# Warming matmuls taken out of the inner steps of a kernel's second layer

**Trace summary.** How to read it: one execution, slowest core, us unless ns; L and a number is a source line. 1 busy time by engine, 2 the same in 40 slices (tenths; PEclk the granted TensorE clock), 3 DMA queues, 4 the chain that set the end, 5 groups by cost and what they waited for, 6 DMA issues and landing times.

```text
span 1150.2 us, 18952 instructions
## 1 busy us (share of the span) xinstructions
PE 1099.7 (96%) x5862; PEld 938.8 (82%) x5863; DVE 889.8 (77%) x1703; ACT 590.2 (51%) x1092; POOL 214.9 (19%) x200
## 2 busy tenths in 40 slices
PE   5999999999999999999989899988999999999995
PEld 4788888888888888888868889978788888888884
DVE  6599899998989989899887998968367666466461
ACT  3677667677766667666644322232154534344330
POOL 2411100111101111001103223122123233132231
PEclk9999999999999999999998979988999999999998
DMA  6211011110111110111012200073355656366211
GB/s 229 92 47 38 10 46 46 46 46 3 43 46 46 46 45 2 44 46 46 1 68 89 74 1 0 1 292 136 126 187 171 230 179 211 96 216 203 70 32 17
DMA packets 20245, 96.73 MB, mean 84 GB/s; under 512 B 4256, under 2 KB 4272, under 8 KB 13040
## 3 DMA queue, kind: packets, MB, share of 16 engines
q1 hardware_dynamic: 15152, 86.54, 21.0%
q0 software_dynamic: 5056, 9.72, 4.4%
HBM read 87.85 MB, written 9.18 MB: 84 GB/s over the span
## 4 chain that ended last, share of the span: by engine, by line
PE 80%; DVE 11%; ACT 3%; issue 3%; DMA 1%; DVEq 0%; POOL 0%; ACTq 0%; SPq 0%; POOLq 0%
PE proj L1302 11%; PE proj L1303 10%; PE proj L1304 10%; PE turn L1419 3%; PE gate L1302 3%; PE up L1304 3%; PE gate L1303 3%; PE up L1302 3%; PE gate L1304 3%; PE up L1303 3%; PE y_ps L1303 3%; PE y_ps L1304 3%; PE y_ps L1302 3%; PE mix L1363 3%; PE score L1409 2%
## 5 line engine op out<-in xcount | busy, mean ns | idle before, releaser
L831 DVE TENSOR_TENSOR w_lo<-w_raw,w_hi 128x2048 fp32r<-128x2048 f32 x48 | 108.4, 2290 | 46.1 <-ACT w_hi L765 26.5
L414 POOL TENSOR_TENSOR qbd_lo<-qT,qbd_hi 32x256 fp32r<-32x256 f32 x64 | 47.8, 747 | 477.1 <-PE score L1410 454.3
L672 ACT ACTIVATE keys<-proj 64x512 fp32r<-64x512 f32 x128 | 75.9, 593 | 103.5 <-PE proj L1304 101.8
L765 ACT ACTIVATE w_hi<-w_raw 128x2048 fp32r<-128x2048 f32 x48 | 90.1, 1910 | 51.3 <-PE y_ps L1304 32.4
L800 ACT ACTIVATE gate_tanh<-gate 128x512 f32<-128x512 f32 x38 | 22.7, 598 | 162.0 <-PE up L1304 162.0
L1302 PE MATMUL proj<-ctx_hi,wk_hi 128*128 128x512 f32 x256 | 101.8, 397 | 1.9 <-issue 0.8
L1302 PE MATMUL proj<-wv_hi,ctx_hi 128*128 128x512 f32 x256 | 103.0, 402 | 0.0
L1303 PE MATMUL proj<-wv_lo,ctx_hi 128*128 128x512 f32 x256 | 100.5, 393 | 0.0
L1304 PE MATMUL proj<-wv_hi,ctx_lo 128*128 128x512 f32 x256 | 100.3, 392 | 0.0
L1303 PE MATMUL proj<-ctx_lo,wk_hi 128*128 128x512 f32 x256 | 100.1, 391 | 0.0
L1304 PE MATMUL proj<-ctx_hi,wk_lo 128*128 128x512 f32 x256 | 100.0, 391 | 0.0
(11 more groups left out here) (263 smaller groups left out, 2857.3 us busy)
## 6 DMA issues: line engine op xcount, KB each, us to landing
w_raw<-in_gate_up SPq DMA_DIRECT2D x16, 2048.0 KB, 8.0
ctx_raw<-in_ctxT SPq DMA_DIRECT2D x16, 1024.0 KB, 4.8
w_raw<-in_down SPq DMA_DIRECT2D x16, 1024.0 KB, 6.4
mask_raw<-in_mask SPq DMA_DIRECT2D x32, 128.0 KB, 2.5
l_raw<-in_wk SPq DMA_DIRECT2D x2, 1024.0 KB, 6.0
normed_rows<-xn SPq DMA_DIRECT2D x8, 256.0 KB, 9.0
out<-resid SPq DMA_DIRECT2D x8, 256.0 KB, 9.1
resid<-in_x SPq DMA_DIRECT2D x2, 512.0 KB, 3.7
```

Source lines behind the costliest of these rows:

```text
L672: nc.scalar.activation(keys[own, j, half, :], proj[u % 2][own, :], ACT.Copy).then_inc(kv_hi, 1)
L765: nc.scalar.activation(hi, raw, ACT.Copy).then_inc(piece_hi[n], 1)
L831: return nc.vector.tensor_tensor(out_lo, whole, hi.bitcast(F32), ALU.subtract)
```

**Starting point.**

| | before |
|---|---|
| median of 3 runs | 1148.2 us (1146.28 to 1150.23) |
| profiled execution, its own time | 1151.95 us |
| its span in the trace | 1150.2 us |
| TensorE matmul (PE) busy | 1099.7 us, 96% |
| TensorE weight load (PEld) busy | 938.8 us, 82% |
| VectorE (DVE) busy | 889.8 us, 77% |
| ScalarE (ACT) busy | 590.2 us, 51% |
| GpSimd (POOL) busy | 214.9 us, 19% |
| mean granted TensorE clock | 0.98 |

**Task.**

```python
def _L0_attn_ref(x, Wq1, bq1, Wk1, bk1, Wk2, bk2, Wproj, bproj):
    V = x
    K = jnp.exp(_linear(x, Wk1, bk1))
    K_cum = jnp.cumsum(K, axis=1) + 1e-06
    S = jnp.cumsum(K * V, axis=1) / K_cum
    Q = jax.nn.sigmoid(_linear(x, Wq1, bq1))
    O_ar = S * Q
    E = concat([zero, V[:, 1:, :] - O_ar[:, :-1, :]])
    K2 = _ma_k_activation(_linear(concat([zero, x[:, :-1, :]]), Wk2, bk2))
    S2 = jnp.cumsum(K2 * E, axis=1)
    Q2 = concat([zero, _ma_q_activation(Q)[:, :-1, :]])
    return _linear(O_ar + S2 * Q2, Wproj, bproj)

x = x + _L0_xattn_ref(_layernorm(x), ctx, ctx, mask, ...)   # layer 1
x = x + _L0_attn_ref(_layernorm(x), ...)                    # layer 2
x = x + _L0_ffn_ref(_layernorm(x), ...)                     # layer 3: 8 experts, 2 for each token
```

**Patch.** The warming matmuls, and the waits that stood only ahead of them, are taken out of steps 1 to 3 ahead of unit 0's products, out of all output projections inside the steps, and out of the turnings inside the steps. Those of step 0 ahead of its products, those in the output projection behind the last step, and those in the turning behind it stay, as do those at the attention's end and in the routing. In a step that is 7 + 16 + 10 warming matmuls.

```diff
             def unit_products(g, u):
                 n = g * 2 + u
-                if u == 0:
-                    if not at_start(g):
-                        pe.wait_ge(l2_act, g * 6 - 3)
+                if u == 0 and at_start(g):
                     pe.wait_ge(t2_hi, g * 4 + 2)
                     keep_warm(keys2[0], 4)
                     pe.wait_ge(t2_hi, g * 4 + 4)
                     keep_warm(keys2[0], 3)
@@
             def second_output(g):
                 pe.wait_ge(wp_split, 1)
-                if not at_start(g):
-                    pe.wait_ge(lg_out, g * 2)
-                for link in (7, 8, 9, 10, 11):
-                    pe.wait_ge(links, (g * 2 + 1) * LINKS + link)
-                    keep_warm(swap[0], 3 if link < 11 else 4)
                 pe.wait_ge(o_lo_done, g * 2 + 2)
@@
             def normed_turned(g):
-                pe.wait_ge(l2_done, g * 2 + 2)
-                keep_warm(swap[0], 3)
-                pe.wait_ge(bn3, g * 2 + 2)
-                keep_warm(swap[0], 4)
-                pe.wait_ge(rstd3_done, g + 1)
-                keep_warm(swap[0], 3)
+                if at_end(g):
+                    pe.wait_ge(l2_done, g * 2 + 2)
+                    keep_warm(swap[0], 3)
+                    pe.wait_ge(bn3, g * 2 + 2)
+                    keep_warm(swap[0], 4)
+                    pe.wait_ge(rstd3_done, g + 1)
+                    keep_warm(swap[0], 3)
```

**After the run.** About level: a run takes 0.28% more time than it did.

The kernel with the change takes 1152.01 us, the median of 8 runs (1150.45 to 1154.38); the kernel before, run beside it, 1148.20 us (8 runs, 1146.28 to 1152.08). The ratio is 1.0028, with a 95% interval of 1.0018 to 1.0038: some 3.2 us slower.

The account below looks back on a forecast made before the run. The prediction took VectorE's chain to bound the steps and TensorE the path behind the last one. From 1148.2 us it took off 0.5 and added 1.5 us for the clock: 1149.2 us, range 1146.5 to 1152.5 us.

Parts of the forecast that it names:

- TensorE looks full, but much of it is warming that it reaches late.: Second layer's steps: in step 2, sixteen warming matmuls (3.73 us) and ten (2.39 us) run without idle time before them, pure delay.
- VectorE's chain sets the step's pace; 0.5 us comes through, once.: Second layer's steps: of some 6 us of TensorE's time per step, about 0.5 us reaches the layer's end, once.
- The two waits behind the turning: VectorE's waits in the steps for what TensorE feeds, 0.23 and 0.28 us, the source of the 0.5 us gain.
- Inside the steps the time freed covers the lower clock.: Second layer's steps: products after TensorE's new idle times start at the lower clock, but the time freed covers that.
- Behind the last step it doesn't: the last turning, the logits and the projection are on the path, at 1.5 us.: From about 752 us: ten microseconds at clock 0.5 would cost 3.2 us more; half taken, 1.5 us.
- the sum: Whole kernel: 1148.2 - 0.5 + 1.5 = 1149.2 us, no change at this resolution; within 0.3% had chance 0.72.

**Why the prediction's range held, and which of its parts missed.**

**The main cause.** The change made the kernel slower by 0.28% (medians of 1152.0 against 1148.2 us) mainly because it took away the ten small matmuls ahead of the last turning inside the steps. With only these ten taken out of the kernel before, and all others kept, it took 1154.4 us beside 1150.2 us, ratio 1.0033 [1.0021, 1.0046]; with only these put back into the changed kernel the ratio fell from 1.0028 to 1.0010 [1.0000, 1.0019], with medians of 1150.7 and 1150.6 us. So the other removals cost some 0.1%, and 0.19% at most by the interval. That these ten are the cause is shown by the repeated runs; by what path they cost it all isn't.

**"TensorE looks full, but much of it is warming that it reaches late."** True. TensorE's busy time fell by 17 us and the steps got no longer.

**"VectorE's chain sets the step's pace; 0.5 us comes through, once."** The first half is true, the second isn't shown. The two waits behind the turning are gone and the steps took 71.24 us where the trace of before has 72.00, 0.76 us for a forecast of 0.5 us. But the kernel with only the last ten taken out has no such waits either and takes 71.25 us, though its code up to there is that of before. What differs is the clock in step 1: in the trace of before it is at 0.52 from 676 to 690 us, TensorE comes 1.7 us later to the turning in step 2, and the waits follow. With the change and only the last turning's ten put back, step 1 was at the same 0.52 over the same 14 us, and there are no waits and 71.24 us. So the removal gives room against such a stretch, and nothing where there is none. The prediction took a wait of one trace for one of every execution; how many have it isn't shown.

**"Inside the steps the time freed covers the lower clock."** True. The granted clock is 0.51 over 14 us from the end of step 2 into step 3, where it was 1.00, and VectorE's chain doesn't notice: it takes 35.54 us from pick-up to pick-up, against 35.55 us in the kernel with only the last ten out, which has the full clock there.

**"Behind the last step it doesn't: the last turning, the logits and the projection are on the path, at 1.5 us."** The place and the mechanism were right; the term was mis-sized in the trace. The turning takes 1.97 us for 1.12 us and the logits 3.59 us for 2.25 us, and the projection starts 1.8 us later relative to the turning; but the clock rises sooner within the projection, so that the stretch is 0.83 us longer in the changed kernel's trace. Other kernels whose logits ran at the low clock show 1.0 to 1.6 us. The granted clock there is 0.51 over ten microseconds, of the two levels 1.2 and 2.4 GHz the lower.

**Where the sum came out too small.** It took all that lies behind the last projection as unchanged, booked a gain of 0.5 us that need not exist, and forecast 1149.2 us, 1.0 us of loss, where 3.2 us were measured with an interval of 2.1 to 4.4 us (0.0018 to 0.0038 of 1148.2 us). The range of 1146.5 to 1152.5 us held the median of 1152.01 us by half a microsecond, and that was luck: the kernel before had medians of 1148.2 to 1150.6 us from one set of executions to the next. One thing that the sum left out is that the routing has warming matmuls on the path: eighteen ahead of the first turning of gathered rows. In the changed kernel's trace they ran at the low clock for longer, 7.13 us in place of 5.91 us, for 1.21 us more in the stretch from the routing's end. It can't be the whole account: in the kernel with only the last ten taken out, which lost as much, the traced execution doesn't have this term (5.62 us). One more kernel, with the ten ahead of every turning out, has another low stretch of some four microseconds in the first expert tile, for 1.5 us.

**What stays open.** Removing the last ten costs 3.8 us by the ratio and 4.2 us by the medians, and traces show 0.8 to 1.6 us of it at the place itself. Where the rest arises isn't shown. Low-clock stretches further on, as single traces have them, are a candidate, but their amount alone isn't the answer: executions of the changed kernel with the same mean granted clock of 0.972 took 1150.45 us and 1154.08 to 1154.38 us. Either the low stretches fall in other places, or something else varies. Nor do single traces settle it, as both traces of the kernel before have low stretches, at the attention's end and in step 1, each of which another kernel's trace lacks in the same code.

By the Trainium skill, "TensorE: Matmul & The Clock Gate", section "Part 1: The HAM clock gate (the "warmup" mystery)", the low clock is the default that activity releases, and the window in which the hardware watches that activity runs freely, not aligned with the kernel's start. This case's traces agree in part: idle times of 3.2 to 5.4 us ahead of the turning were followed by a granted clock of 0.5, one of 2.25 us was followed by it in one kernel and not in another (logits 3.58 against 2.42 us), and in step 1 the same code with idle times of 1.7 and 0.8 us met the low clock in both traces of the kernel before and not with only the last ten out. But the two traces of the kernel before had their low stretches in the same places, within a quarter of a microsecond.

**What to carry to other kernels.**

Small matmuls that only keep the clock up are to be judged one place at a time, by who waits behind them. Where another engine's chain sets the pace they can go at little or no cost (0.1% here, and 0.19% at most by the interval), even though the clock then falls; ahead of a stretch in which TensorE itself is the path, ten of them here were worth 0.3%. When one is taken out, look also at the next warming matmuls downstream: a fixed number of them on the path is itself work whose length follows the clock, and it should be no larger than the wait that it fills. And before a wait in one trace is booked as a gain, it should be seen in a second trace with another mean clock: the 0.5 us here stood beside a low-clock stretch that another trace of the same code doesn't have.

**What the runs showed of the hardware that was not expected.**

The clock also fell with warming in place: with ten warming matmuls ending 2.25 us ahead of the last turning the logits still ran at the low clock (3.58 us). And low stretches come and go in code that wasn't edited, behind an edit and ahead of it: the same eighteen matmuls took 5.62, 5.91, 7.13 and 7.22 us in different kernels, and the router logits in step 1 took 3.42 us in the kernel before and 1.85 us in a kernel with the same code up to there. Whether an edit moves them or only the execution differs, single traces can't say. With VectorE as the limit, a TensorE at half its clock over 14 us cost nothing measurable (35.54 against 35.55 us from pick-up to pick-up).
